# Two unused 32-byte tensors in SBUF ahead of the weights and of the streamed tiles

## The chip, the cores and the metric

The kernel runs on all eight cores of one Trainium2 chip, each with inputs of its own and no exchange between them. The metric is the device time in microseconds (us) of the slowest core, from launch to end.

## The reference

A transformer block on x of shape (4, 1024, 128): half a feed-forward step, an attention step, half a feed-forward step, each behind a layer norm and each added to x.

```python
def ffn(x):                       # k0, k1, k2 hold only +1 and -1
    h = concatenate([x, -x], -1)              # 256 wide
    h = relu(s0 * (h @ k0)) * 2               # 256 -> 512
    h = relu(s1 * (h @ k1)) * 2               # 512 -> 512
    return s2 * (h @ k2)                      # 512 -> 128
def attn(x):
    q, k, v = x @ Wq.T + bq, x @ Wk.T + bk, x @ Wv.T + bv
    qk = q @ k.T
    theta = 0.5 + 0.2*sigmoid(qk) + 0.15*tanh(qk) + 0.1*relu(qk)
    return softmax(theta) @ v @ Wo.T + bo
x = x + 0.5 * ffn(layernorm(x))
x = x + attn(layernorm(x))
x = x + 0.5 * ffn(layernorm(x))
```

## The kernel before

Core 2b+h computes the 512 queries of half h of batch entry b. For its keys and values it needs all 1024 tokens of the entry, so it runs the first feed-forward step on all of them. The tokens are taken in units of 256 (two tiles of 128); units 0 to 3 are the four units of the first feed-forward step, units 4 and 5 the two of the second, on the core's own queries.

A feed-forward step holds tokens in the columns. `layer_0`, `layer_1` and `layer_2` (from L954 on, all issued through `run_steps`, L943 to L952, whose matmul has line L948) each multiply a 128x128 block of signs by a 256-column tile of activations. The signs are the stationary operand, which TensorE loads with an instruction of its own ahead of each product (LDWEIGHTS, the engine PEld of the profile); the activations are the moving operand, streamed past them. The activations are split into a high part (written by ScalarE, rounded to float32r, L395 and L400) and a low part (the rest, by VectorE, L616 and L622), and each block of signs meets both. The page counts 48 such products of 256 columns on `xn_t` (eight in each of six units) and 232 on `h1` and `h2`.

```python
yield z, w0[:, 2 * p + i, :], xn_t[:, slot(g), part, :]      # layer_0: out, stationary, moving
yield z, w1[:, t, 2 * p + i, :], h1[:, slot(g), part, t, :]  # layer_1
```

The last unit's `layer_2_by_token` swaps the two: h2 is stationary and w2 moves (16 products of 128 columns). The attention step has transposes by an identity (`transpose_x` L916, `transpose_ffn` L984, `transpose_keys` L989, `transpose_theta` L1009: the data is stationary, `ident` moves), 6 products for the queries, 24 with 512 moving columns for the scores, and `attend_both` (L1014: `p_t` stationary, 130 columns of `value` moving, each product run as two passes). `keep_warm` (L1023) issues products on a constant at the start.

The order of all work on each engine is written out by hand, with a semaphore for each kind of result; the diff changes none of it.

**Where the tensors lie.** SBUF tensors are allocated in the order of their `sb(...)` calls, each from the next multiple of 32 bytes of every partition. 16,384 bytes of DMA scratch and four constants come first, so `x_sb` begins at 16,512. From the shapes follow the starts (bytes within a partition) and what is left of them when divided by 64:

| tensor | before | mod 64 | after | mod 64 |
|---|---|---|---|---|
| x_sb, k0_u8, k1_u8, k2_u8, w_raw | 16,512 to 24,192 | 0 | same | 0 |
| w0 (signs of layer 0) | 27,360 | 32 | 27,392 | 0 |
| w1 (signs of layer 1) | 29,408 | 32 | 29,440 | 0 |
| w2 (signs of layer 2) | 37,600 | 32 | 37,632 | 0 |
| w_bias, wo_t, w_query, w_val, ident, centre | 39,712 to 43,808 | 32 | 32 more | 0 |
| ffn_t, stats, mean_var, rstd, token_scale, xn | 44,448 to 50,592 | 32 | 32 more | 0 |
| xn_t (moving, layer 0) | 54,688 | 32 | 54,752 | 32 |
| h1, h2 (moving, layers 1 and 2) | 62,880, 95,648 | 32 | 64 more | 32 |
| key_t, key_f, value, query_t, terms, tanh_h, tanh_f, p_t | 128,416 to 198,112 | 32 | 64 more | 32 |

The blocks within w0, w1 and w2 are 512 bytes apart and those within xn_t, h1 and h2 1,024 bytes, so every operand of layers 0 to 2 has the remainder of its tensor. A row of `value` has 520 bytes, so its eight rows begin at remainders 32, 40, 48, 56 (tokens of the core's half) and 0, 8, 16, 24 (the other half).

Of the kernel before, what the change touches and what calls it, by code (L numbers as in the profile page):

```python
# [11 lines left out]
U8 = mybir.dt.uint8  # L12

P = 128
# [78 lines left out]
def macaron_kernel(nc, x, w, b, bo, k0, k1, k2, s, out):  # L93
# [19 lines left out]
    with ExitStack() as ctx:  # L113
        def sb(name, shape, dt=F32):
            return ctx.enter_context(nc.sbuf_tensor(name, shape, dt))
# [12 lines left out]
        s_col = sb("s_col", [P, 3])  # L128
        bo_wide = sb("bo_wide", [P, D])

        w0 = sb("w0", [P, T1, P], F32R)
        w1 = sb("w1", [P, T1, T2, P], F32R)
        w2 = sb("w2", [P, T2, D], F32R)
# [17 lines left out]
        token_scale = sb("token_scale", [P, 3, 2, 2 * NJ])  # L151
        xn = sb("xn", [P, 2 * NJ, D])

        xn_t = sb("xn_t", [P, 4, 2, PAIR], F32R)
        h1 = sb("h1", [P, 4, 2, T1, PAIR], F32R)
        h2 = sb("h2", [P, 4, 2, T2, PAIR], F32R)
# [1173 lines left out]
```

## Time and profile before

| | us |
|---|---|
| median of 3 runs | 70.81 |
| the three runs | 70.81, 72.11, 70.78 |
| the profiled execution's own time | 70.65 |
| its span on the slowest core (core 6) | 68.5 |
| spans of its eight cores | 67.4 to 68.5 |

The span runs from the first to the last instruction of the slowest core; the 2.15 us of the own time outside it are start and end of the program. PE is TensorE's stream of matmuls and PEld its weight loads, which overlap them. A matmul's duration in the records is longer than the distance to the next, because matmuls are pipelined; the distance ("pace" below) is the length of a stretch divided by its matmuls.

### The profile page before, as it was taken

Reading aid. Unit: us, or ns where it says so; the run is one execution under the profiler, and the core shown is the slowest. Engines: PE = TensorE matmul, PEld = TensorE weight load, DVE = VectorE, ACT = ScalarE, POOL = GpSimd, SP = SyncE. Lnnn points to the kernel's source line nnn. Section 1 sums busy time; section 2 is a strip of 40 time slices with the busy share of each in tenths; the row PEclk is TensorE's granted clock in tenths of the full one; section 3 lists DMA queues with packets and bytes.
Section 4 is the critical chain, followed back from the end, with each engine's and each line's share of the span. In section 5 each row is a group of like instructions: output and inputs, shape, how many; then the busy total and the mean of one; then the engine's idle time right before and its main releaser. Section 6 shows DMA issues by size and latency. Waiting matters only on the chain.

```text
span 68.5 us, 1362 instructions; the slowest of 8 cores (67.4 to 68.5 us)
## 1 busy us (share of the span) xinstructions
PE 64.2 (94%) x512; PEld 60.6 (89%) x512; DVE 51.9 (76%) x151; ACT 36.5 (53%) x77; POOL 13.9 (20%) x43
## 2 busy tenths in 40 slices
PE   5999999999999999999997988999999999999950
PEld 5958999999999999999984858979999999999940
DVE  0018799999149799999999999999996573754760
ACT  0723707661083653188869659999548323633500
POOL 5400061070700047682050000000000000006510
PEclk9999999999999999999999999999999999999996
DMA  0698600000000000000000000000000000000004
GB/s 0 177 218 195 166 11 10 0 0 0 0 0 0 0 5 0 10 0 0 0 5 0 0 0 0 0 0 10 0 0 0 0 0 0 0 10 0 0 10 143
DMA packets 2248, 1.66 MB, mean 24 GB/s; under 512 B 322, under 2 KB 2114, under 8 KB 2242
## 3 DMA queue, kind: packets, MB, share of 16 engines
q1 hardware_dynamic: 1826, 1.31, 7.9%
q10 hardware_dynamic: 416, 0.26, 1.2%
q8 instruction: 4, 0.07, 0.4%
q14 instruction: 2, 0.02, 0.1%
HBM read 1.31 MB, written 0.26 MB: 23 GB/s over the span
## 4 chain that ended last, share of the span: by engine, by line
PE 67%; DVE 27%; issue 1%; DVEq 0%
PE bank L948 39%; PE bank L1014 11%; PE bank L1009 6%; PE bank L1023 5%; DVE terms L671 5%; DVE h L622 4%; DVE x_sb L633 4%; DVE xn L656 3%; PE bank L916 3%; DVE stats L646 3%; DVE terms L681 3%; DVE key_t L661 2%; PE bank L927 2%; DVE mean_var L651 1%; DVE terms L676 1%
## 5 line engine op out<-in xcount | busy, mean ns | idle before, releaser
L948 PE MATMUL bank<-h,w 128*128 128x256 f32 x232 | 32.2, 286 | 0.0
L948 PEld LDWEIGHTS bank<-h,w 128*128 128x128 f32 x232 | 29.1, 189 | 0.0
L622 DVE SCALAR_TENSOR_TENSOR h<-bank,h 128x512 fp32r<-128x512 f32 x24 | 16.0, 682 | 7.4 <-ACT h L400 7.4
L400 ACT ACTIVATE h<-bank 128x512 fp32r<-128x512 f32 x24 | 13.6, 598 | 11.0 <-PE bank L948 10.7
L1014 PE MATMUL bank<-value,p_t 128*128 128x130 f32 x64 | 8.3, 277 | 0.0
L948 PE MATMUL bank<-xn_t,w 128*128 128x256 f32 x48 | 8.3, 285 | 0.0
L1014 PEld LDWEIGHTS bank<-value,p_t 128*128 128x128 f32 x64 | 7.8, 192 | 0.1
L948 PE MATMUL bank<-key_t,query_t 128*128 128x512 f32 x24 | 7.3, 421 | 0.5 <-ACT key_t L413 0.5
L332 POOL TENSOR_TENSOR token_scale<-mean_var,eps_mhalf 128x2 f32<-128x2 f32 x6 | 1.2, 195 | 32.3 <-DVE mean_var L651 32.3
L948 PEld LDWEIGHTS bank<-xn_t,w 128*128 128x128 f32 x48 | 6.7, 189 | 0.0
L436 ACT ACTIVATE p_t<-bank 128x512 f32<-128x512 f32 x8 | 4.8, 604 | 2.0 <-PE bank L1009 2.0
L676 DVE SCALAR_TENSOR_TENSOR terms<-terms,row_max,tanh_h 128x512 f32<-128x512 f32 x8 | 5.7, 744 | 0.0
L395 ACT ACTIVATE xn_t<-bank 128x256 fp32r<-128x256 f32 x6 | 2.3, 385 | 6.3 <-PE bank L916 6.2
L948 PEld LDWEIGHTS bank<-key_t,query_t 128*128 128x128 f32 x24 | 4.2, 189 | 1.3 <-ACT key_t L413 0.7
L681 DVE SCALAR_TENSOR_TENSOR terms<-tanh_f,terms 128x512 f32<-128x512 f32 x8 | 5.3, 681 | 0.0
L1009 PE MATMUL bank<-ident,terms 128*128 128x128 f32 x32 | 4.8, 275 | 0.5 <-DVE terms L676 0.4
L432 ACT ACTIVATE tanh_f<-bank 128x512 f32<-128x512 f32 x8 | 4.7, 613 | 0.7 <-DVE terms L671 0.7
L428 ACT ACTIVATE tanh_h<-bank 128x512 f32<-128x512 f32 x8 | 4.9, 610 | 0.2
L646 DVE BATCH_NORM_STATS2 stats<-x_sb 128x6 f32<-128x128 f32 x20 | 4.7, 282 | 0.1
L1009 PEld LDWEIGHTS bank<-ident,terms 128*128 128x128 f32 x32 | 3.6, 141 | 1.2 <-ACT value L424 0.8
L1023 PE MATMUL bank<-const-bfloat16-1.0 128*128 128x128 bf16 x32 | 3.7, 307 | 0.8 <-PEq L1318 0.8
L335 POOL TENSOR_TENSOR token_scale<-token_scale,eps_mhalf 128x2 f32<-128x2 f32 x6 | 4.3, 718 | 0.5
(77 smaller groups left out, 73.7 us busy)
## 6 DMA issues: line engine op xcount, KB each, us to landing
k_u<-k_dram ACTq DMA_DIRECT2D x2, 128.0 KB, 3.9
x_sb<-x_dram SPq DMA_DIRECT2D x2, 128.0 KB, 3.1
x_sb<-x_dram SPq DMA_DIRECT2D x1, 256.0 KB, 5.4
w_raw<-w_dram SPq DMA_DIRECT2D x1, 256.0 KB, 5.9
out_dram<-x_sb SPq DMA_DIRECT2D x2, 128.0 KB, 1.7
k_u<-k_dram SPq DMA_DIRECT2D x1, 128.0 KB, 3.7
k_u<-k_dram SPq DMA_DIRECT2D x1, 64.0 KB, 5.2
bo_wide<-bo_dram SPq DMA_DIRECT2D x1, 64.0 KB, 5.0
```

Of the source, the lines that this page charges most:

```text
L400: nc.scalar.activation(out_ap, z, ACT.Relu).then_inc(done, 1)
L428: nc.scalar.activation(tanh_h[:, h, j, :], score_ps(h, j), ACT.Tanh, scale=0.5).then_inc(tanh_half_done, 1)
L432: nc.scalar.activation(tanh_f[:, h, j, :], score_ps(h, j), ACT.Tanh).then_inc(tanh_full_done, 1)
L436: nc.scalar.activation(p_t[:, h, j, :], theta_ps(h, j), ACT.Exp, scale=K_RELU).then_inc(exps_done, 1)
L622: nc.vector.scalar_tensor_tensor(out_ap, z, 0.0, high.bitcast(F32), ALU.max, ALU.subtract).then_inc(done, 1)
L646: last = nc.vector.bn_stats(stats[:, ln, j, :], x_sb[:, j, :])
L676: nc.vector.scalar_tensor_tensor(terms[:, h, j, :], terms[:, h, j, :], row_max[:, 1, j:j + 1], tanh_h[:, h, j, :], ALU.subtract, ALU.add). ...
L681: nc.vector.scalar_tensor_tensor(terms[:, h, j, :], tanh_f[:, h, j, :], K_TANH / (K_SIGMOID / 2), terms[:, h, j, :], ALU.mult, ALU.add).th ...
L948: last = nc.tensor.matmul(out_ap, lhs, rhs, start=(n == 0 and bool(at & START)), stop=(n == len(made) - 1 and bool(at & DONE)), skip_group ...
L1009: last = nc.tensor.transpose(theta_ps(h, j)[:, cols], terms[:, h, j, cols], ident[:])
L1014: last = nc.tensor.matmul(att_both_ps(j), p_t[:, h, j, t * P:(t + 1) * P], value[:, h * NJ + t, :], start=(t == 0 and bool(at & START)), s ...
L1023: nc.tensor.matmul(bank[b_][:, 0:P], ones, ones, start=True, stop=True)
```

## The change

Two tensors of 32 bytes in each partition are allocated and never used: one ahead of w0, one between xn and xn_t. Everything between the two moves up by 32 bytes, everything behind the second by 64. No instruction, wait, shape or order is changed, and what is allocated still fits.

```diff
         bo_wide = sb("bo_wide", [P, D])
 
+        sb("gap_weights", [P, 32], U8)
         w0 = sb("w0", [P, T1, P], F32R)
         w1 = sb("w1", [P, T1, T2, P], F32R)
         w2 = sb("w2", [P, T2, D], F32R)
@@
         xn = sb("xn", [P, 2 * NJ, D])
 
+        sb("gap_streams", [P, 32], U8)
         xn_t = sb("xn_t", [P, 4, 2, PAIR], F32R)
         h1 = sb("h1", [P, 4, 2, T1, PAIR], F32R)
         h2 = sb("h2", [P, 4, 2, T2, PAIR], F32R)
```

## Rows read from the trace of the kernel before

**Rows 1.** The page: busy time by engine, and TensorE's granted clock in 40 slices.

```profile
PE 64.2 (94%) x512; PEld 60.6 (89%) x512; DVE 51.9 (76%) x151; ACT 36.5 (53%) x77; POOL 13.9 (20%) x43
...
PEclk9999999999999999999999999999999999999996
```

**Rows 2.** Cores: span and mean granted TensorE clock.

```profile
core 0: 67.7 us, clock 0.997
...
core 2: 68.5 us, clock 0.994
...
core 6: 68.5 us, clock 0.991
```

**Rows 3.** The page: the chain that ended last, by engine.

```profile
PE 67%; DVE 27%; issue 1%; DVEq 0%
```

**Rows 4.** Chain of core 6 in order of time: start us, us, engine, line.

```profile
6.06 1.05 PE bank L948 x8
...
7.79 2.36 PE bank L948 x20
10.15 0.22 PE bank L916 x2
10.37 1.41 PE bank L948 x12
...
11.99 10.60 PE bank L948 x90
22.59 0.23 PE bank L984 x2
...
22.94 0.62 DVE x_sb L633 x2
...
48.64 0.90 PE bank L1014 x8
...
49.82 0.90 PE bank L1014 x8
50.72 0.44 PE bank L1009 x4
51.15 0.95 PE bank L948 x8
...
54.68 0.94 PE bank L948 x8
...
55.73 9.09 PE bank L948 x78
```

**Rows 5.** The same chain on core 0.

```profile
11.80 10.25 PE bank L948 x90
...
22.39 0.62 DVE x_sb L633 x2
...
50.63 0.94 PE bank L948 x8
...
55.20 8.82 PE bank L948 x78
```

**Rows 6.** Core 6, L948 from 13 to 22 us: duration ns min/median/max.

```profile
L948 PE MATMUL bank<-h,w x65: 281/281/281, 13.2 to 22.0; 128*128 128x256 f32 x65
```

**Rows 7.** Core 0, L948 from 13 to 22 us: duration ns min/median/max.

```profile
L948 PE MATMUL bank<-h,w x68: 276/276/282, 13.0 to 21.8; 128*128 128x256 f32 x68
```

**Rows 8.** Core 6, L948 from 51.2 to 51.35 us: duration ns min/median/max.

```profile
L948 PE MATMUL bank<-xn_t,w x3: 288/293/367, 50.9 to 51.2; 128*128 128x256 f32 x3
```

**Rows 9.** VectorE groups of core 6: busy us, mean ns of one, idle before.

```profile
L633 DVE SCALAR_TENSOR_TENSOR x_sb<-bank,token_scale,x_sb 128x128 f32<-128x128 f32 x10 | 3.0, 345 | 0.7 <-PE bank L984 0.7
...
L656 DVE TENSOR_SCALAR xn<-x_sb,mean_var,rstd 128x128 f32<-128x128 f32 x8 | 2.4, 341 | 0.0
```

**Rows 10.** Windows of core 6: window, us, busy PE, PEld, DVE, ACT, POOL, clock.

```profile
15.00:20.00 5.00, 5.00 (x45) 5.00 (x44) 2.59 (x12) 1.50 (x3) 1.50 (x4) 1.00 0.00 0
...
55.00:60.00 5.00, 5.00 (x45) 5.00 (x44) 2.96 (x8) 2.18 (x4) 0.00 (x0) 1.00 0.00 0
```

## The prediction

> **What bounds the kernel now.** I read the page first. TensorE is busy for 94% of the span and its weight loads for 89%, VectorE for 76%; the granted clock is full, the 2.4 GHz level, until the end [rows 1]. Then the chain that ended last: 67% of it is TensorE and 27% VectorE [rows 3]. In order of time it has two long stretches of TensorE, up to about 22.8 us and from about 41 us on, and a middle in which VectorE's residuals, statistics and score terms follow one another [rows 4]. In the first and last stretches the reader should look for nothing that waits: 90 products in a row from 11.99 us, 78 from 55.73 us. There VectorE is busy for only 2.59 and 2.96 us of 5 [rows 10], so in these stretches the time is the number of products times their pace, and another engine has slack to follow a faster pace.
>
> So the change, which touches no instruction, can act in one place that matters: the pace of one product with its weight load. The 256 moving columns at one column in each cycle of 2.4 GHz would be 106.7 ns. Core 6 takes 10.60 us for the 90 products, 117.8 ns each [rows 4]. Core 0 takes 10.25 us for the same 90, 113.9 ns each [rows 5]. The same program, the same addresses, the same granted clock, but two paces. They are no scatter: on core 6 each of 65 products lasts 281 ns, smallest, median and largest alike [rows 6], while core 0's lie at 276 with few above [rows 7]. A stream falls into one of two steady patterns and stays there. That something other than the column count sets the pace, and that two patterns exist with identical code, is what an alignment can act on. Both operands of these products begin 32 bytes past a multiple of 64 before the change.
>
> Core 6 is the slowest core at 68.5 us and core 0 needs 67.7 us [rows 2]. Their difference of 0.8 us is made in the long stretches: 10.60 against 10.25 is 0.35 us, 9.09 against 8.82 is 0.27 us. From 22.94 to 51.15 us on core 6 are 28.21 us, and from 22.39 to 50.63 us on core 0 are 28.24 us: the middle is alike [rows 4, 5].
>
> **The change part by part.** First, the instructions. None is added, removed or moved, no wait and no queue is changed, and the unused tensors are written by nobody. That costs nothing, and no cover is needed for it.
>
> Second, w0, w1 and w2 go from remainder 32 to 0, while xn_t, h1 and h2 keep 32. How many products of the chain does this touch? With 256 columns it has 8, 20, 12, 90, 8 and 8, and 70 of the last 78 (the other 8 are the first half of the by-token products, with 128 columns): 216 in all [rows 4]. The 72 or so between 22.8 and 41 us lie beside VectorE's chain and count for nothing. Each ns of pace is therefore worth 0.216 us.
>
> What the pace becomes, no row shows, so it is bounded from both sides. Below: the nearest rows are products with 128 moving columns, where the weight load is all that remains, four transposes in 0.44 us or 110 ns each [rows 4]. A pace of 110 ns saves 7.8 ns, 1.7 us over 216 products. The plain column count, 106.7 ns, is the furthest end: 11.1 ns, 2.4 us. Above: after a restart core 6 shows products of 293 ns against 281 in its steady pattern [rows 8]. Since 5 ns of duration between the two steady patterns went with 3.9 ns of pace, I estimate 12 ns of duration as 9.4 ns of pace, so 127 ns, and 2.0 us more. Between these ends lies the pattern that this kernel already has on core 0, and it is the nearest row of all, since it is the same product. I take it: with the weights' blocks beginning on a multiple of 64, the slower pattern, in which the weight reads and the moving reads get in each other's way, is left, and all cores run like core 0. That is 3.9 ns for 216 products, 0.84 us at most; core 0 itself, whose pattern is not clean everywhere, is 0.8 us shorter. I take 0.8 us.
>
> Third, the other operands whose remainder changes. ident, as the moving operand of the transposes, and the small tensors go from 32 to 0. For stationary operands the trace has both remainders already: the two transposes of x_sb (remainder 0) take 0.22 us and the two of ffn_t (remainder 32) 0.23 us [rows 4]. For VectorE, writing x_sb at remainder 0 takes 345 ns and writing xn at remainder 32 takes 341 ns, at the same 128x128 [rows 9]. I cost all of them at nothing, from -0.1 to +0.1 us.
>
> Fourth, the tensors behind the second gap move by 64 bytes, the same for both operands of the scores and of the attention products. Their remainders don't change: nothing, and the same bounds.
>
> The sum is made against the profiled execution: 70.65 us with a span of 68.5 and 2.15 us around it. 70.65 - 0.8 is 69.85 us. The median of the runs lies 0.16 us above that execution, so 70.0 us.
>
> If TensorE gets faster in the last stretch, what is late next is still the tail behind it: the last residual tiles and the output DMA wait for its last product and move with it whole.
>
> **The rivals.** *A, nothing happens.* The trace has a case in which the relative start changes by 32 bytes: the attention products of one half read `value` at remainders 32 to 56, those of the other half at 0 to 24, against p_t at 32 both times. Eight of each take 0.90 us (the pieces at 48.64 and 49.82 us) [rows 4]. That speaks for A. Against it: these have 130 moving columns and their pace is near that of a bare weight load, so the moving side has slack there that the 256-column products lack. Under A the two patterns remain, some core is always in the slower one, and the median stays at 70.8 us. The Trainium skill (TensorE: Matmul & The Clock Gate, "Step-by-step: what each phase is for") says that TensorE has two independent SBUF read ports, so that loading the next weights takes no read bandwidth from the running matmul. By that rule no offset between weights and moving tiles can matter and the time is A's. The two paces of one program show a coupling of some kind, which the rule as stated does not lead one to expect, but no row here shows where it sits.
>
> *B, more is won.* If what remains above 106.7 ns also comes from both operands starting at the same remainder, the pace goes below core 0's to about 110 ns. 216 times 7.8 ns is 1.7 us: 69.1 us, and down to 68.4 at the column count. For it: 7 ns of core 0's pace are unexplained. Against it: the moving tiles' own start does not change, and a part of the 7 ns may be theirs.
>
> *C, the other side.* Weights and moving tiles now begin 32 bytes apart, and the steady pattern becomes the one seen after restarts, in which each weight load comes late for its product. At 127 ns instead of 117.8, 216 products cost 2.0 us: 72.8 us. For it: the pattern occurs, though it decays within a few products today [rows 8]. It decides from 124.4 ns on (1.42 us over 216 products is 6.6 ns each); a steady 120 ns would be 0.5 us and no difference that counts.
>
> **How the numbers follow.** The forecast (all cores as core 0, 69.6 to 70.4 us) has 0.38, A 0.27, B 0.19, C 0.16. About 2%, 1.4 us, is what a measurement of this kernel can tell from no change: faster by over 2% is below 69.4 us, slower above 72.2 us. B lies mostly, not all, beyond the first bound, and the forecast's tail adds a little: 0.20. Of C some 0.13 are beyond the second. Within 2%: 0.67. For the range I leave out the furthest part of B and the furthest of C: 68.6 to 72.2 us.
>
> **What the changed profile would show.** If I am right, MATMUL durations of L948 on the slowest core have the median 276 ns, not 281, the piece of 90 products is near 10.25 us and that of 78 near 8.8 on every core, the spans of the cores lie within about 0.4 us near 67.6, and the transposes, the attention pieces of 0.90 us and the middle of 28.2 us are unchanged. If the durations still split into 276 and 281 from core to core, it is A. If the 90 products take about 9.9 us, it is B; if 11 us or more, C. Wrong in another way would be a longer middle (VectorE then paid for the offset) or a granted clock below 1.00 in the long stretches.

## The result, and the profile after

The changed kernel takes 71.06 us (median of 20 runs, 70.73 to 72.30), the kernel before 70.73 us in 20 runs beside it. The ratio is 1.0051, with a 95% interval from 1.0036 to 1.0065: slower by half a per cent, 0.36 us. That lies inside the range that I gave and within 2%, but on the other side of where I forecast: 0.8 us less was expected. The profiled execution took 71.01 us. In some runs of either kernel, three of the changed kernel's 20 (72.1 to 72.3 us), one core or more took over 1 us longer than in the rest, and the ratios leave these runs out.

The page of its slowest core (core 3), answering to [rows 1]: TensorE is busy for 64.6 us instead of 64.2 and its weight loads for 61.3 instead of 60.6, while VectorE, ScalarE and GpSimd and the granted clock are those of before. The chain that ended last is again 67% TensorE and 27% VectorE [rows 3].

```profile
span 68.9 us, 1362 instructions; the slowest of 8 cores (68.1 to 68.9 us)
...
PE 64.6 (94%) x512; PEld 61.3 (89%) x512; DVE 51.9 (75%) x151; ACT 36.6 (53%) x77; POOL 13.8 (20%) x43
...
PEclk9999999999999999999999999999999999999997
```

The spans and mean granted clock of three of its cores, answering to [rows 2]; core 5 is the fastest of the eight, core 3 the slowest.

```profile
core 0: 68.5 us, clock 1.000
...
core 3: 68.9 us, clock 0.994
...
core 5: 68.1 us, clock 1.000
```

The chain of core 3 in order of time (start us, us, engine, line; every line number has moved up by two), answering to [rows 4]:

```profile
7.99 2.37 PE bank L950 x20
10.35 0.22 PE bank L918 x2
10.57 1.43 PE bank L950 x12
...
12.22 10.64 PE bank L950 x90
22.86 0.23 PE bank L986 x2
...
23.20 0.62 DVE x_sb L635 x2
...
48.98 0.90 PE bank L1016 x8
...
51.05 0.44 PE bank L1011 x4
51.49 0.95 PE bank L950 x8
...
56.08 9.13 PE bank L950 x78
```

The same on core 5, the fastest, answering to [rows 5]:

```profile
11.46 10.64 PE bank L950 x90
...
22.44 0.62 DVE x_sb L635 x2
...
50.72 0.94 PE bank L950 x8
...
55.30 9.12 PE bank L950 x78
```

The reader should hold the pieces of 90 and 78 beside those of before. Before, core 0 took 10.25 and 8.82 us for them and core 6 took 10.60 and 9.09 [rows 4, 5]. Now the slowest and the fastest core agree to 0.01 us, at 10.64 and 9.13, and the other six show 10.64 to 10.66 and 9.12 or 9.13. That is 118.3 ns for a product of the first stretch. The split into two patterns is gone, and what has gone is the *fast* one. The spans still differ, by 0.8 us, because the cores reach the first stretch at different times (11.46 and 12.22 us). The middle moved little: from 23.20 to 51.49 us on core 3 are 28.29 us, and from 22.44 to 50.72 us on core 5 are 28.28, against 28.21 and 28.24 before. From the end of the 90 products to the piece of 8 near 51 us it is 28.62 to 28.65 us on the eight cores and was 28.56 to 28.59, so 0.07 us more on each.

The durations (ns, smallest, median, largest) of L950 from 13 to 22 us on core 3 and on core 5, answering to [rows 6] and [rows 7]:

```profile
L950 PE MATMUL bank<-h,w x65: 277/281/285, 12.8 to 22.0; 128*128 128x256 f32 x65
```

```profile
L950 PE MATMUL bank<-h,w x67: 276/280/285, 12.8 to 21.8; 128*128 128x256 f32 x67
```

Neither of the old patterns is left. Where all products of a core lasted 281 ns, or 276, they now run from 276 or 277 to 285 within one stretch. The distances between the starts of the single products repeat every eight, to within 1 ns: 116, 116, 120, 117, 122, 118, 117 and 122 ns, 118.3 in the mean. The windows of core 3, answering to [rows 10], show that nothing else came in: TensorE has its 45 products in each 5 us, VectorE 2.57 and 3.17 us of work, the clock is full.

```profile
15.00:20.00 5.00, 5.00 (x45) 5.00 (x44) 2.57 (x12) 1.25 (x3) 1.70 (x5) 1.00 0.00 0
55.00:60.00 5.00, 5.00 (x45) 5.00 (x44) 3.17 (x9) 1.92 (x4) 0.00 (x0) 1.00 0.00 0
```

**Where the 0.36 us come from.** Over the eight cores of the profile before, the piece of 90 has a mean of 10.43 us (four cores at 10.24 or 10.25, four at 10.60 or 10.61) and that of 78 one of 8.95 (four at 8.82, four at 9.09). They are not the same four: cores 1, 2 and 6 were in the slow pattern in both stretches. After, the means are 10.65 and 9.13. That is 0.22 and 0.17 us more, 0.40 before rounding. On a core that had the slow pattern in both stretches, as core 6 had, it is only 0.05 and 0.04. The shorter pieces add 0.06 us on the mean core and the middle 0.07, together 0.5 us, and the mean of the eight spans did go from 68.0 to 68.5 us. The time is that of the slowest core. Before, the two slowest (2 and 6) were in the slow pattern twice, and such a core loses less than the mean one; 0.36 us were measured. Core 3 now ends 0.4 us after core 6 then, and 0.23 us of that is a later start of the 90 products (12.22 against 11.99 us), on which the layout had no effect: its mean over the cores is 11.8 us both times.

### The profile page after: what moved, and what is told of

It reads as the page before. It is cut to its first block, busy times and chain, and to the rows that moved or that the text cites. A ratio compares the mean times of both kernels' runs of the same rounds, so it can differ in the third digit from the quotient of the medians.

```text
span 68.9 us, 1362 instructions; the slowest of 8 cores (68.1 to 68.9 us)
## 1 busy us (share of the span) xinstructions
PE 64.6 (94%) x512; PEld 61.3 (89%) x512; DVE 51.9 (75%) x151; ACT 36.6 (53%) x77; POOL 13.8 (20%) x43
## 4 chain that ended last, share of the span: by engine, by line
PE 67%; DVE 27%; issue 1%; DVEq 0%
PE bank L950 40%; PE bank L1016 11%; PE bank L1011 6%; PE bank L1025 5%; DVE terms L673 5%; DVE h L624 4%; DVE x_sb L635 4%; DVE xn L658 3%; PE bank L918 3%; DVE stats L648 3%; DVE terms L683 3%; DVE key_t L663 2%; PE bank L929 1%; DVE mean_var L653 1%; DVE terms L678 1%
## 5 line engine op out<-in xcount | busy, mean ns | idle before, releaser
L950 PE MATMUL bank<-h,w 128*128 128x256 f32 x232 | 32.4, 286 | 0.0
L950 PEld LDWEIGHTS bank<-h,w 128*128 128x128 f32 x232 | 29.3, 189 | 0.0
L950 PE MATMUL bank<-xn_t,w 128*128 128x256 f32 x48 | 8.7, 295 | 0.0
L950 PE MATMUL bank<-key_t,query_t 128*128 128x512 f32 x24 | 7.3, 421 | 0.5 <-ACT key_t L415 0.5
L950 PEld LDWEIGHTS bank<-xn_t,w 128*128 128x128 f32 x48 | 7.1, 201 | 0.0
L950 PEld LDWEIGHTS bank<-key_t,query_t 128*128 128x128 f32 x24 | 4.2, 189 | 1.3 <-ACT key_t L415 0.7
```

The source lines that it names most:

```text
L950: last = nc.tensor.matmul(out_ap, lhs, rhs, start=(n == 0 and bool(at & START)), stop=(n == len(made) - 1 and bool(at & DONE)), skip_group ...
```

## The experiments

The theory after the result: the pace depends on where the weights start *relative to* the moving tiles, and the change had set another relative start, not better weights. The rivals: it is the weights' own start, the moving tiles' own start, or a shift of something else. The relative start ("offset" below) is the start of the weights minus that of the moving tile, in bytes of a partition; the first experiments still took it modulo 64.

**One gap without the other.** e1_first_gap_only:

```diff
+        sb("gap_weights", [P, 32], U8)
         w0 = sb("w0", [P, T1, P], F32R)
```

> Only the first gap: w0, w1, w2 and xn_t, h1, h2 (and all behind them) begin on multiples of 64 bytes, so the relative start is 0 as before the change. Theory 'offset' (what counts is how far the weights begin from the moving tiles, modulo 64): the two patterns of before return, durations of 276 and 281 ns, the 90 products take 10.25 or 10.60 us depending on the core, and the time is that of before, 70.7 us (ratio 0.997 to 1.003). Theory 'weights' (signs that begin on a multiple of 64 are read worse against any tile): as after the change, 10.6 to 10.7 us for the 90 products on every core, 71.0 us. Theory 'tiles' (a 1,024-byte tile that begins off a multiple of 64 costs one more read): pace below 113 ns on every core, 90 products in under 10.1 us, 69.5 us or less.

e2_second_gap_only:

```diff
+        sb("gap_streams", [P, 32], U8)
         xn_t = sb("xn_t", [P, 4, 2, PAIR], F32R)
```

> Only the second gap: the signs stay 32 bytes past a multiple of 64, the streamed tiles begin on multiples of 64. The relative start is 32 bytes as after the change, with the roles exchanged. Theory 'offset': as after the change, one mixed pattern on every core, about 118.4 ns a product, 90 products in 10.65 us, 71.0 to 71.1 us (ratio 1.004 to 1.007). Theory 'weights': as before, 70.7 us, with cores at 276 and at 281 ns. Theory 'tiles': faster than before, 69.5 us or less.

e3_gaps_of_64:

```diff
+        sb("gap_weights", [P, 64], U8)
         w0 = sb("w0", [P, T1, P], F32R)
```

> One gap of 64 bytes ahead of w0 and none ahead of xn_t: all remainders modulo 64 stay as before the change, all addresses from w0 on move by 64 bytes. It asks whether adding unused bytes and moving addresses does something by itself, whatever the remainder. 'Offset', 'weights' and 'tiles' all say: as before, two patterns, ratio 0.997 to 1.003. Rival: the bit of 64 counts as well (for ScalarE, VectorE or TensorE); then the spans differ from before by more than 0.3 us.

The first gap alone takes 70.41 us, a ratio of 0.9959 [0.9938, 0.9980]: faster. The second alone takes 71.09 us, 1.0065 [1.0041, 1.0088]: the change's loss. Both tensors moved by 64 take 70.62 us, 0.9984 [0.9959, 1.0009]: no difference. The chain of e1's slowest core (core 5), and the durations of its L949 from 13 to 22 us:

```profile
11.93 10.23 PE bank L949 x90
```

```profile
L949 PE MATMUL bank<-h,w x68: 276/276/283, 13.1 to 21.9; 128*128 128x256 f32 x68
```

and the chain of e2's slowest core (core 3):

```profile
12.35 10.65 PE bank L949 x90
```

In e2 the weights lie exactly where they lay before, and the stretch has the 10.65 us of the changed kernel. So it is not the weights' own start. In e1 the moving tiles have kept the weights company on a multiple of 64, and all eight cores are in the fast pattern in the first stretch (10.23 or 10.24 us), five of eight in the last (8.81). The two patterns of before have returned, as 'offset' said, but the ratio lies below the 0.997 that it allowed: more cores are in the fast pattern than before. So the place counts for something beyond an offset modulo 64, and these three runs do not say for what.

**TensorE alone, four starts by four.** In m1_offsets_256 the kernel is reduced to streams of 22 such products, with weights and moving tiles at 0, 16, 32 and 48 past a multiple of 64:

> No part of the reference is computed: TensorE alone runs 48 streams of 22 float32r products with 256 moving columns, for four starts of the weights (0, 16, 32, 48 bytes past a multiple of 64) times four starts of the moving tiles, three times over, with one to three constant products between the streams; no other engine works meanwhile. Theory 'offset': the pace depends only on the difference of the two starts; differences 0 give steady 113.3 or 117.8 ns, differences of 32 the mixed 118.4 ns. Theory 'weights' or 'tiles': the pace depends on one start alone. Rival: with no other engine at work all sixteen are at 107 to 110 ns, and the patterns come from ScalarE's and VectorE's traffic.

The pace of a stream is here and below the mean distance between its last nine starts, since the first products of a stream come slower; each of these runs of TensorE alone was executed once. m1 fitted neither theory. Equal starts did not give 113.3 or 117.8 ns; (0, 0) and (32, 32) gave 120.0 ns, as did two unequal pairs, and all 16 pairs lie between 116.5 and 120.4 at the full clock. None came to the 107 to 110 ns of the rival, though no other engine was at work: ScalarE's and VectorE's traffic is not what slows these products. What had gone wrong became visible from the addresses: each tensor of this kernel is 64 bytes past a multiple of 256 long, so the remainders modulo 256 differed from pair to pair. In the kernel itself the weights start at 224 and the moving tiles at 160 modulo 256 (27,360 and 54,688; w1, w2, h1 and h2 have the same remainders), an offset of 64, and not of 0.

**All offsets modulo 512, in two orders.** m4_offsets_in_two_orders gives the weights wt_a to wt_p starts of 0 to 480 bytes past a multiple of 1,024 in steps of 32, with one moving tensor on a multiple of 1,024. The first order visits banks and tiles as the kernel does, the second alternates.

```diff
+            weights.append(sb("wt_" + letter, [P, 5 * P], F32R, 1024)[:, 8 * r:8 * r + 4 * P])
```

> No part of the reference is computed: TensorE alone runs 64 streams of 22 float32r products with 256 moving columns. Moving tiles begin on a multiple of 4,096 bytes or of 1,024 after it, the weights 0, 32, 64, ... 480 bytes past such a multiple (wt_a to wt_p), first in the kernel's order (two products in a row read the same moving tile and fill the two halves of one bank), then in the order of the experiment before (a new tile and a new bank for each product), all of it twice. Theory 'offset modulo 64': every second start alike, in the kernel's order 113.3 or 117.8 ns for the even ones and 118.4 for the odd. Rival 'higher bits': the pace changes with 64, 128 or 256 bytes too, and some start is better than any that the kernel had. Rival 'order': the order of the experiment before is what gave 120 ns where the kernel has 113 to 118, and the kernel's order gives those back with no other engine at work; if it doesn't, ScalarE's and VectorE's traffic or the way in decides the pattern.

TensorE's timeline (start us, us of the group, line, names, count). L146 is the kernel's order, L139 the alternating one, and every group has 22 products (core 5):

```profile
18.26 2.75 PE L146 MATMUL bank<-mv,wt_c 128*128 128x256 f32 x22
...
23.63 2.88 PE L146 MATMUL bank<-mv,wt_e 128*128 128x256 f32 x22
...
29.14 2.84 PE L146 MATMUL bank<-mv,wt_g 128*128 128x256 f32 x22
...
40.06 2.83 PE L146 MATMUL bank<-mv,wt_k 128*128 128x256 f32 x22
...
56.38 2.88 PE L139 MATMUL bank<-mv,wt_a 128*128 128x256 f32 x22
...
61.87 2.84 PE L139 MATMUL bank<-mv,wt_c 128*128 128x256 f32 x22
...
78.20 2.88 PE L139 MATMUL bank<-mv,wt_i 128*128 128x256 f32 x22
...
105.61 2.83 PE L146 MATMUL bank<-mv,wt_c 128*128 128x256 f32 x22
...
116.79 2.74 PE L146 MATMUL bank<-mv,wt_g 128*128 128x256 f32 x22
...
161.27 2.74 PE L139 MATMUL bank<-mv,wt_g 128*128 128x256 f32 x22
```

The groups differ by their 21 distances: 2.88 against 2.75 us is 6 ns for each. Read wt_a (offset 0) and wt_i (256): the same, while half that distance does not repeat (wt_b and wt_f, 32 and 160, have 118.3 and 120.1 ns). So the period is 256. Read wt_c (64): 2.75 us once, 2.84 and 2.83 at other times. It has two patterns, 113.3 and 117.8 ns between the starts, and these are the two patterns of the kernel before. wt_g (192) has the same two, and in both orders, so the order of banks and tiles is not what makes them. The others have one pattern or two that lie close. The theory of an offset modulo 64 fell here.

**Finer steps, two moving starts, three ways in.** m5_offsets_and_ways_in goes in steps of 16 bytes, moves the moving tensor by 32, and changes what runs just ahead of each stream.

> No part of the reference is computed: TensorE alone, streams of 18 float32r products with 256 moving columns in the kernel's order. Weights 0, 16, 32 ... 240 bytes past a multiple of 1,024 (wt_a to wt_p), moving tiles on such a multiple (mv_a) or 32 bytes past it (mv_b), and three ways into the stream: behind one constant bf16 product, behind two, and behind two float32 products. Theory 'offset modulo 256': mv_b repeats the paces of mv_a two letters later, whatever the way in, except that offsets 64 and 192 show 113.3 or 117.8 ns depending on the way in. Rival 'own start': mv_a and mv_b differ at equal offset. It also asks whether some offset between the multiples of 32 gives 113.3 ns, or less, by every way in.

With mv_b, 32 bytes further, each pattern comes with the weights that are 32 bytes further: the fast one with wt_g (offset 96 - 32) in the first way in, as with wt_e (64) in the second:

```profile
58.81 2.38 PE L141 MATMUL bank<-mv_b,wt_e 128*128 128x256 f32 x18
...
63.32 2.31 PE L141 MATMUL bank<-mv_b,wt_g 128*128 128x256 f32 x18
...
95.11 2.30 PE L141 MATMUL bank<-mv_a,wt_e 128*128 128x256 f32 x18
```

What counts is thus the offset modulo 256. What selects between the two patterns of one offset is not only what runs just ahead: in the first way in, with the same products ahead of it, wt_e on mv_a had 113.3 ns on four cores and 117.8 on the other four. Between the starts of products, in ns, from all cores of m4 and m5:

| offset | 0 | 16 | 32 | 48 | 64 | 80 | 96 | 112 | 128 | 144, 160 | 176 | 192 | 208 | 224 | 240 |
|---|---|---|---|---|---|---|---|---|---|---|---|---|---|---|---|
| pace | 120 | 118.3 | 118.3 | 117.5 to 118.4 | 113.3 or 117.8 | 118.6 to 119.2 | 117.5 to 119.4 | 119.4 to 120.9 | 118.1 to 120 | 119.6 to 120.2 | 117.8 to 118.5 | 113.3 or 117.8 | 116.7 | 116.6 to 118.1 | 117.0 to 120 |

With this, most of m1 falls into place: (0, 0) and (32, 32) are offset 0. It does not explain m1 fully. Its pairs (16, 16) and (48, 48) are offset 0 as well and gave 116.6 to 118.5 ns; there the moving tiles start at 208 and 112 modulo 256, no multiples of 32. The table was made with moving tiles at 0 and 32 modulo 256; the whole kernels below try seven starts on multiples of 32, and for other starts it is not known to hold.

**The forecast of that table, in the kernel.** Five versions move the streams, and one the weights too. Not all were forecast from the whole table: e4 was expected along with m4, before any of it was known, and e5 to e7 from m4's part of it. For e4_streams_by_64, e5_offset_192, e6_offset_224 and e7_offset_128 the edit is one line, with N = 64, 128, 96 and 192:

```diff
+        sb("gap_streams", [P, N], U8)
         xn_t = sb("xn_t", [P, 4, 2, PAIR], F32R)
```

> One gap of 64 bytes ahead of xn_t, none ahead of w0: remainders modulo 64 as before the change, but weights and streamed tiles lie 64 bytes further apart. Theory 'offset modulo 64': as before, two patterns of 276 and 281 ns, ratio 0.995 to 1.003. Rival 'higher bits': another pattern, as after the change, and a ratio off by 0.005 or more.

> One gap of 128 bytes ahead of xn_t. Start of the weights minus start of the moving tiles, modulo 256, goes from 64 to 192. Theory 'offset modulo 256' (from the experiment with TensorE alone: 0 gives 120.0 ns, 32 gives 118.2, 64 gives 113.3 or 117.8, 96 gives 117.5 or 118.9, 128 gives 118.8, 160 gives 120.0, 192 gives 113.3 or 117.8, 224 gives 116.7 or 117.8): two patterns as before, durations of 276 and 281 ns, 70.3 to 70.8 us, ratio 0.993 to 1.002. Rival: in the whole kernel, where the other engines work, the higher bits do nothing and the time is that of before exactly; or the pace differs from both values.

> One gap of 96 bytes ahead of xn_t: offset 224 modulo 256, and 32 modulo 64 as in the change. Theory 'offset modulo 256': 116.7 or 117.8 ns, so faster than the change and near before: mean pace 117 to 118 ns, ratio 0.996 to 1.002 against before. Theory 'offset modulo 64' (32 is bad wherever it comes from): 118.4 ns and a ratio of 1.005 as with the change.

> One gap of 192 bytes ahead of xn_t: offset 128 modulo 256, 0 modulo 64. Theory 'offset modulo 256': 118.8 ns on every core, slower than before: ratio 1.004 to 1.009. Theory 'offset modulo 64': as before, two patterns, ratio 1.000.

e8_offset_208, the only offset at which m5 knew no slow pattern:

```diff
+        sb("gap_weights", [P, 16], U8)
+        w0 = sb("w0", [P, T1, P], F32R, 16)
...
+        sb("gap_streams", [P, 96], U8)
```

> Weights 16 bytes up (their start need only be a multiple of 16), streamed tiles 128 bytes up: offset 208 modulo 256. With TensorE alone this was the one offset that gave 116.6 to 116.8 ns by every way into the stream. Theory 'offset modulo 256': every core has a mean pace near 116.7 ns away from restarts, none the 117.8 of the slowest core before; 216 products at 0.9 ns less are 0.2 us less, 70.4 to 70.6 us, ratio 0.996 to 0.999. Rival 'whole kernel': with the kernel's own restarts the pattern isn't reached and the time is that of before or worse.

**Offset 64 at other places.** e9_first_gap_288 (only gap_weights, of 288 bytes: both operands where e1 has them modulo 256) and e10_all_by_160 (only gap_weights, of 160):

> One gap of 288 bytes ahead of w0, none ahead of xn_t: offset 64 as before the change and as with the first gap alone; weights and tiles stand where the first gap alone puts them modulo 256 (0 and 192), 256 bytes further on. Theory 'place modulo 256' (at offset 64 the way into the fast or the slow pattern depends on where both stand modulo 256): the mean of the cores' paces is 115 to 116 ns again and the ratio 0.994 to 0.998. Rival 'chance': the gain of the first gap alone was its chip or its few runs; ratio 0.999 to 1.002.

> One gap of 160 bytes ahead of w0: offset 64 again, weights and tiles at 128 and 64 modulo 256, half a period away from the experiment above. Theory 'place modulo 256': the share of products in the fast pattern differs from the experiment above, toward that of before (ratio 0.998 to 1.001), if the place counts in full; if only the place modulo 128 counts, it repeats the experiment above (ratio 0.994 to 0.998). Rival 'chance': as before, 0.999 to 1.002, in both.

All versions in one table. The pieces are in us, over the eight cores of the profiled execution; the sum is that of the two means against before.

| | w, moving mod 256 | offset | 90 products | 78 products | sum of means | time ratio [95%] |
|---|---|---|---|---|---|---|
| before | 224, 160 | 64 | 4 at 10.25, 4 at 10.60 | 4 at 8.82, 4 at 9.09 | 0 | 1 |
| after | 0, 224 | 32 | 10.65 | 9.13 | +0.40 | 1.0051 [1.0036, 1.0065] |
| e1 | 0, 192 | 64 | 8 at 10.24 | 5 at 8.81, 3 at 9.09 | -0.23 | 0.9959 [0.9938, 0.9980] |
| e2 | 224, 192 | 32 | 10.65 | 9.13 | +0.40 | 1.0065 [1.0041, 1.0088] |
| e3 | 32, 224 | 64 | 5 at 10.24, 3 at 10.60 | 2 at 8.80, 6 at 9.09 | +0.01 | 0.9984 [0.9959, 1.0009] |
| e4 | 224, 224 | 0 | 10.79 | 9.24 | +0.64 | 1.0102 [1.0068, 1.0136] |
| e5 | 224, 32 | 192 | 5 at 10.21, 3 at 10.60 | 9.09 | +0.06 | 1.0009 [0.9980, 1.0039] |
| e6 | 224, 0 | 224 | 10.51 | 9.01 | +0.14 | 0.9994 [0.9976, 1.0011] |
| e7 | 224, 96 | 128 | 7 at 10.68, 1 at 10.80 | 7 at 9.15, 1 at 9.24 | +0.48 | 1.0079 [1.0044, 1.0114] |
| e8 | 240, 32 | 208 | 10.51 | 9.01 | +0.14 | 1.0003 [0.9983, 1.0022] |
| e9 | 0, 192 | 64 | 8 at 10.23 | 5 at 8.81, 3 at 9.09 | -0.23 | 0.9951 [0.9924, 0.9978] |
| e10 | 128, 64 | 64 | 2 at 10.25, 6 at 10.60 | 6 at 8.79, 2 at 9.09 | 0.00 | 0.9990 [0.9969, 1.0012] |

The stretches of e4's slowest core and of e8's, from their chains:

```profile
12.18 10.79 PE bank L949 x90
```

```profile
11.96 10.51 PE bank L950 x90
```

and offset 192 in e5, where the durations (13 to 22 us) of core 0 and core 1 show two patterns once more:

```profile
L949 PE MATMUL bank<-h,w x66: 279/279/280, 13.1 to 21.9; 128*128 128x256 f32 x66
```

```profile
L949 PE MATMUL bank<-h,w x70: 276/276/363, 12.8 to 22.0; 128*128 128x256 f32 x70
```

Three things follow. The table made with TensorE alone gave the pace of the whole kernel at every offset tried: 10.79 us for 90 is 119.9 ns (table: 120), 10.68 is 118.7 (118.1 to 120), 10.51 is 116.8 (116.7), 10.21 and 10.60 are 113.4 and 117.8. e4, whose remainders modulo 64 are those of before, goes against the theory of modulo 64 and for the rival 'higher bits'. The larger sums of the two pieces tell the time ratio: +0.64 us belongs to +0.72 us, +0.48 to +0.56, +0.40 to +0.36 and +0.46, -0.23 to -0.29 and -0.35. And e8 missed what was hoped of it, a ratio of 0.996 to 0.999: its cores are all at 116.8 ns, better than the 117.8 of a slow core before, but the time did not move. The mean of its pieces is 0.14 us above that of before, since the fast pattern went too. The slowest core does not feel this: over the runs that the ratios use, e6 has a mean span of 68.14 us over the cores, 0.14 more than before, and e8 68.09, 0.06 more, while the slowest core's span has a mean of 68.44 and 68.45 us as before (68.45). With the cores alike, the slowest lies closer to the mean.

e9 repeats e1 core count by core count, and its ratio of 0.9951 lies in the range expected for a place modulo 256; e10, at the same offset, goes back to 0.9990. So e1's gain was not chance, and at offset 64 the place of both operands counts as well. Two of the expected paces were missed: e9 has 113.7 ns in the first stretch where 115 to 116 were expected, and e6 116.8 where 117 to 118 were.

**Which products feel it.** m6_columns_and_types runs 14 products of each kind at offsets 0, 32, 64, 128 and 192 (the letters a to e): float32r with 512 and 128 columns, and bfloat16 with 256 and 512.

> No part of the reference is computed: TensorE alone, streams of 14 products, at offsets 0, 32, 64, 128 and 192 (wt_a to wt_e): float32r with 512 and with 128 moving columns, then bfloat16 with 256 and with 512 columns. If weight reads and moving reads of 4-byte elements hinder each other, bfloat16 with 256 columns runs at 107 to 110 ns whatever the offset, and float32r with 512 columns needs more than 220 ns and changes with the offset by no more than the 256-column products do (one weight load each), 4 to 8 ns. Rival 'moving reads alone are slow': float32r with 512 columns is at 226 to 236 ns at every offset alike. With 128 columns the weight load sets the pace and the offset changes it by under 3 ns.

TensorE's timeline, some groups of 14, of its slowest core (core 0):

```profile
29.29 1.76 PE L144 MATMUL bank<-mv,wt_b 128*128 128x128 f32 x14
...
32.57 1.76 PE L144 MATMUL bank<-mv,wt_d 128*128 128x128 f32 x14
...
35.87 1.69 PE L144 MATMUL bank<-mv_bf,wt_bf_a 128*128 128x256 bf16 x14
...
39.04 1.69 PE L144 MATMUL bank<-mv_bf,wt_bf_c 128*128 128x256 bf16 x14
...
59.15 3.47 PE L144 MATMUL bank<-mv,wt_a 128*128 128x512 f32 x14
...
62.56 3.51 PE L144 MATMUL bank<-mv,wt_b 128*128 128x512 f32 x14
```

bfloat16 does not know the offset: 109.1 ns at 256 columns and 215.8 at 512, at all five. float32r with 512 columns knows it, and by another rule than with 256: 228 to 230 ns at 0, 229 at 192, and 232 to 233.4 at 32, 64 and 128. float32r with 128 columns takes 111.6 to 111.8 ns at every offset.

## Why the prediction was wrong, point by point

- **What bounds the kernel: borne out.** The pace of 256-column products sets the two long stretches. The versions lie 0.5% below to 1.0% above before, and the sum of their two pieces follows.
- **216 products, 0.216 us for each ns: too much.** From the mean of before (10.43 us, 115.9 ns) to 118.3 ns are 2.4 ns in the first stretch and, by 0.17 us over 78, 2.2 ns in the last. The pieces of 20, 12, 8 and 8 rose by only 0.06 us together on the mean core, about 1.1 ns for each product, and in e1, with the first stretch fast on every core, the piece of 20 still took 2.29 to 2.36 us. So the 3.9 ns were to be had in the two long pieces alone: 10.60 less 10.23 and 9.09 less 8.81 are 0.65 us on core 6, and not 0.84. The 0.8 us between cores 6 and 0 were misread as well. The text's own terms, 0.35 and 0.27, make 0.62; the rest is that core 6 reached the first stretch 0.19 us later (11.99 against 11.80 us).
- **The step that failed: what the pace becomes.** "The slower pattern, in which the weight reads and the moving reads get in each other's way, is left, and all cores run like core 0" took the faster of two patterns as the one that weights on a multiple of 64 would keep, and that carried the forecast. It was a choice without a row behind it: the rows showed that two patterns exist, not what selects them. In fact the pair of 113.3 and 117.8 ns belongs to an offset of 64 (or 192) bytes modulo 256. The change made the offset 32, at which one pattern of 118.3 ns exists. The weights' remainder modulo 64 plays no part by itself: e2 leaves it at 32 and has the same 10.65 us.
- **Modulo 64 was the wrong ruler.** My remark that both operands "begin 32 bytes past a multiple of 64", an offset of 0, hid that they were 64 apart modulo 256. An offset that really is 0 was the worst tried in the kernel: e4, +0.72 us.
- **Rival C had the direction.** The weights came 32 bytes apart from the tiles in the sense that mattered, and all cores got slower. Its size was wrong: 118.3 ns and not 127. The text's own aside, that "a steady 120 ns would be 0.5 us and no difference that counts", is where the kernel went.
- **Rival A fell.** Durations no longer split into 276 and 281. The Trainium skill's rule (TensorE: Matmul & The Clock Gate, "Step-by-step: what each phase is for") gives each operand a read port of its own, by which no offset could matter. The runs agree for bfloat16 (109.1 ns with 256 columns at the five offsets tried) and for float32r with 128 columns (111.6 to 111.8 ns). For float32r with 256 columns what follows from the rule does not hold, 113.3 to 120.9 ns as the offset changes, and the measurement decides.
- **Rival B** did not happen; no stream of products with 256 float32r columns had a steady pace below 113.3 ns.
- **The parts costed at nothing** were nearly that: transposes 0.22 and 0.44 us and attention pieces 0.90, as before; the middle grew by 0.07 us, within the 0.1 that was allowed. The products beside VectorE's chain number 64 by the page's counts (280 less 216) and not 72. The cores' spans did not come together within 0.4 us, though their paces did: their starts differ by 0.76 us, which I had not counted.

What stays open. Why the pace of float32r products depends on where weights and moving tiles lie to each other was not seen. And at offset 64 the share of cores in the fast pattern differs by place: 8 of 8 in the first stretch at weights 0 (e1, and again e9, 256 bytes further), 4 of 8 at 224, 5 at 32, 2 at 128, each from one profiled execution; the time ratios of e1 and e9 against e3 and e10 agree with it. In the streams of TensorE alone the way in changes the pattern, but cores with the same way in can differ too, as the cores of the kernel do. How the place and the way in select it is not settled.

## What to carry to other kernels

Where TensorE streams float32r products back to back, compare the durations and pieces of equal work from core to core before anything else: two steady levels under a full clock mean that the layout is worth a try. Take the start of the weights minus that of the moving tile modulo 256 and time it; with 256 columns, 64 with weights on a multiple of 256 was the best here (e1 and e9, 0.4 to 0.5% below before), and 0 the worst that a whole kernel tried. With 512 columns 64 was among the slowest (233.4 ns), so the offset has to be timed for the products at hand. Don't argue from a pattern seen before a change to the pattern after it: a change of layout draws a new set.

## What the runs showed of the hardware that was not expected

- A product of 256 float32r columns has paces from 113.3 to 120.9 ns at the full clock, by the offset of its operands modulo 256 in steps of 16 bytes; in a whole kernel that is 1.5% between the best and the worst layout tried (0.9951 and 1.0102).
- At offsets 64 and 192 the pace is bistable, 113.3 or 117.8 ns. The stream keeps the pattern it falls into, for 90 products as for 22. What runs ahead of it can change which one, but does not alone decide: eight cores with the same instructions split four to four.
- bfloat16 is not only free of this. At 256 columns it is 4 to 12 ns faster than float32r, 109.1 ns, and at 512 columns 12 to 18 ns, 215.8. An estimate from the gap that the Trainium skill gives for an isolated matmul at the full clock (TensorE: Matmul & The Clock Gate, "Back-to-back issue gap"), the columns divided by 2.4 plus 2.5 ns, is 109.2 and 215.8 ns: these two kinds, each product with its weight load, meet it, and no float32r stream here does.
